# One tile's message in a relational graph layer: from two POOL additions to one strided DVE sum

## What was changed

The second tile's message is made on DVE by one reduction over the innermost of a rearranged view (four inputs, 256 elements apart); the first tile's message stays on POOL. The waits follow.

```diff
@@ -709,13 +709,13 @@
                 def at(ap):
                     return bass.IndirectOffsetOnAxis(ap=ap, axis=0)
 
-                def message(e, er, u):
-
-                    waits(pool, "pool", (prod_done, 2 * e + u + 1), (msg_ready, 2 * e + u))
-                    G.tensor_tensor(half[:, :], prod[:, u, 0:2 * D], prod[:, u, 2 * D:4 * D], op=ALU.add).then_inc(half_ready, 1)
-
-                    waits(pool, "pool", (half_ready, 2 * e + u + 1), (agg_done, 2 * e + u - 3))
-                    G.tensor_tensor(msg[:, er % 2, u, :], half[:, 0:D], half[:, D:2 * D], op=ALU.add).then_inc(msg_ready, 1)
+                def message(e, er):
+
+                    waits(pool, "pool", (prod_done, 2 * e + 1), (msg_ready, 2 * e))
+                    G.tensor_tensor(half[:, :], prod[:, 0, 0:2 * D], prod[:, 0, 2 * D:4 * D], op=ALU.add).then_inc(half_ready, 1)
+
+                    waits(pool, "pool", (half_ready, e + 1), (agg_done, 2 * e - 3))
+                    G.tensor_tensor(msg[:, er % 2, 0, :], half[:, 0:D], half[:, D:2 * D], op=ALU.add).then_inc(msg_ready, 1)
 
                 def gather_x(e, er):
 
@@ -761,7 +761,7 @@
                         gather_sum1(PAIRS, PAIRS)
                         read_table(PAIRS + 1, PAIRS + 1)
                         return
-                    message(e, er, 0)
+                    message(e, er)
                     if layer == 1:
                         if next_pair(g, 2):
                             gather_x(e + 2, er + 2)
@@ -771,7 +771,6 @@
                             gather_sum1(e + 1, er + 1)
                         if next_pair(g, 2):
                             read_table(e + 2, er + 2)
-                    message(e, er, 1)
 
                 all_steps(pool, step)
 
@@ -810,10 +809,16 @@
                 def product(e, u):
 
                     h = h_scaled[:, u, :].rearrange("p (b i) -> p i b", i=DB)
-                    waits(dve, "dve", (wexp_done, 2 * e + u + 1), (h_ready, e + 1), (half_ready, 2 * e + u - 1))
+                    waits(dve, "dve", (wexp_done, 2 * e + u + 1), (h_ready, e + 1), (half_ready, e) if u == 0 else (msg_ready, 2 * e))
                     V.tensor_tensor(prod[:, u, :].rearrange("p (i b o) -> p i b o", o=DB, i=DB),
                                     psum[3][:, :].rearrange("p (i b o) -> p i b o", o=DB, i=DB),
                                     h.unsqueeze(3).broadcast_to([P, DB, B, DB]), op=ALU.mult).then_inc(prod_done, 1)
+
+                def second_message(e, er):
+
+                    waits(dve, "dve", (prod_done, 2 * e + 2), (msg_ready, 2 * e + 1), (agg_done, 2 * e - 2))
+                    V.tensor_reduce(out=msg[:, er % 2, 1, :], in_=prod[:, 1, :].rearrange("p (i n) -> p n i", i=DB),
+                                    axis=AX.X, op=ALU.add).then_inc(msg_ready, 1)
 
                 def carry(e, er, u):
 
@@ -875,6 +880,8 @@
                         x_g = x_sb[:, r, :, :].rearrange("p q d -> p (q d)")
                         V.tensor_tensor(x_g, psum[2][:, :], x_g, op=ALU.add).then_inc(res_ready, 1)
                     if has_pair(g):
+                        second_message(e, er)
+                    if has_pair(g):
                         masks(e, er)
                     if known(g) and g == PAIRS:
                         carry(PAIRS - 1, PAIRS - 1, 1)
```

## What the kernel has to compute

```python
def rgcn_layer(x, src, dst, edge_type, W, root, bias):
    xj = x[src]
    out0 = x @ root + bias
    def body(out, inputs):
        r, Wr = inputs
        mask = (edge_type == r).astype(x.dtype)
        s = jax.ops.segment_sum(xj * mask[:, None], dst, num_segments=N)
        cnt = jax.ops.segment_sum(mask, dst, num_segments=N)
        h = s / jnp.maximum(cnt, 1.0)[:, None]
        hb = h.reshape(N, NUM_BLOCKS, d // NUM_BLOCKS)
        out = out + jnp.einsum('nbi,bio->nbo', hb, Wr).reshape(N, d)
        return (out, None)
    ...
h = relu(layernorm(x))
x = x + rgcn_layer(relu(rgcn_layer(h, ..., W1, root1, bias1)), ..., W2, root2, bias2)
```

## Where the time went without the edit

| | before |
|---|---|
| median of 3 runs | 3169.83 us (3169.21 to 3172.55) |
| profiled execution | 3174.23 us, span 3172.5 us |
| granted TensorE clock, mean | 0.991 of full |
| busy, of the span | PE 2691.4, DVE 2279.2, POOL 2198.2, ACT 1681.2 us |
| 200 to 1300 us (first stage) | PE 1027.71, DVE 822.40, ACT 673.40, POOL 663.15 us of 1100 |
| 1450 to 2500 us (second stage) | PE 915.14, DVE 799.34, ACT 505.46, POOL 812.17 us of 1050 |
| 2650 to 3150 us (third stage) | PE 427.77, DVE 315.98, ACT 307.47, POOL 412.93 us of 500 |

### Profiler output for the unedited kernel

The page is one execution under the profiler, slowest core; times in us unless marked ns, Lnnn a source line. Parts: engine busy times, 40 slices in busy tenths (PEclk is TensorE's granted clock), DMA queues, the critical chain, the costliest instruction groups (busy, mean ns, idle before and its releaser), DMA issues. The chain is left out here.

```text
span 3172.5 us, 68062 instructions
## 1 busy us (share of the span) xinstructions
PE 2691.4 (85%) x15942; PEld 2065.8 (65%) x16187; DVE 2279.2 (72%) x3605; ACT 1681.2 (53%) x3431; POOL 2198.2 (69%) x2209
## 2 busy tenths in 40 slices
PE   0299999999999999997888888888888877888887
PEld 0166666666666666675666666666666647888886
DVE  6677777777777777775777777777777765666665
ACT  0266666666666666664544444444454535666664
POOL 7366666565555656565777777777777767888886
PEclk9999999999999999999999999999999989999999
DMA  0344444444444444444555555555555545665664
GB/s 19 106 140 142 139 140 141 142 142 142 142 142 142 141 141 142 141 142 119 165 162 158 162 159 165 164 161 162 160 165 159 164 131 176 186 187 187 187 189 128
DMA packets 333159, 474.54 MB, mean 150 GB/s; under 512 B 72742, under 2 KB 263569, under 8 KB 332714
## 3 DMA queue, kind: packets, MB, share of 16 engines
q1 hardware_dynamic: 264114, 374.12, 36.2%
q0 software_dynamic: 68992, 99.82, 13.4%
HBM read 265.45 MB, written 209.94 MB: 150 GB/s over the span
## 5 line engine op out<-in xcount | busy, mean ns | idle before, releaser
L715 POOL TENSOR_TENSOR half<-prod 128x512 f32<-128x512 f32 x392 | 503.1, 1283 | 433.4 <-DVE prod L814 424.7
L814 DVE TENSOR_TENSOR prod<-banks,h_scaled 128x1024 f32<-128x1024 f32 x392 | 478.2, 1220 | 358.6 <-PE banks L1045 225.6
L912 ACT ACTIVATE hn<-x_sb,nnmr,nrstd 128x256 f32<-128x256 f32 x784 | 406.8, 597 | 0.8 <-DVE nnmr L801 0.8
L939 ACT ACTIVATE sums<-banks 128x256 f32<-128x256 f32 x392 | 148.3, 378 | 402.9 <-DVE msg L823 389.9
L718 POOL TENSOR_TENSOR msg<-half 128x256 f32<-128x256 f32 x392 | 286.3, 730 | 97.6 <-POOL half L715 76.5
L748 POOL DMA_INDIRECT h1in<-sum,idx_sum x196 | 305.6, 1559 | 53.8 <-issue 50.3
L1064 PE MATMUL banks<-msg,same_dst 128*128 128x256 f32 x784 | 263.2, 418 | 64.9 <-DVE msg L823 64.9
L846 DVE SCALAR_TENSOR_TENSOR o1T_lo<-banks,o1T_hi 128x1024 fp32r<-128x1024 f32 x196 | 240.0, 1225 | 93.1 <-ACT o1T_hi L931 92.9
L1025 PE MATMUL banks<-hT_hi,root_hi 128*128 128x512 f32 x784 | 285.4, 445 | 1.1 <-DVE hT_lo L838 1.1
L786 DVE BATCH_NORM_STATS2 nbn<-x_sb 128x6 f32<-128x512 f32 x392 | 259.0, 701 | 19.6 <-DMA x_sb<-in_x 13.7
L724 POOL DMA_INDIRECT xe<-in_x,ecol x196 | 191.8, 979 | 104.6 <-issue 62.2
(11 more groups left out here) (172 smaller groups left out, 6241.8 us busy)
## 6 DMA issues: line engine op xcount, KB each, us to landing
x_sb<-in_x SPq DMA_DIRECT2D x196, 512.0 KB
out<-x_sb SPq DMA_DIRECT2D x196, 512.0 KB, 2.8
sum<-sums SPq DMA_DIRECT2D x196, 256.0 KB, 3.0
p_src<-psrc_out SPq DMA_DIRECT2D x98, 256.0 KB
h1in<-p_src SPq DMA_DIRECT2D x98, 256.0 KB, 3.4
s1d<-sum SPq DMA_DIRECT2D x98, 256.0 KB, 3.0
s2d<-sum SPq DMA_DIRECT2D x98, 256.0 KB
etab<-edge_table SPq DMA_DIRECT2D x196, 32.0 KB, 2.0
```

What stands on the lines that cost most here:

```text
L715: G.tensor_tensor(half[:, :], prod[:, u, 0:2 * D], prod[:, u, 2 * D:4 * D], op=ALU.add).then_inc(half_ready, 1)
L814: V.tensor_tensor(prod[:, u, :].rearrange("p (i b o) -> p i b o", o=DB, i=DB), psum[3][:, :].rearrange("p (i b o) -> p i b o", o=DB, i=DB) ...
L912: last = A(hn[:, q, :], x_sb[:, r % 4, q, :], ACT.Relu, scale=nrstd[:, q:q + 1], bias=nnmr[:, q:q + 1])
```

## Expected

The second stage's loop through DVE's carry and PE was to bound the change: about 12.2 us a step, 0.6 or so more, 60 us over 98 steps, cut to 48, giving 3218 us, range 3180 to 3245.

## Measured

Run time went up by 10.1%.

The changed kernel takes 3489.31 us (median of 4 runs, 3486.24 to 3490.1) against 3169.52 us for the kernel before in the same measurement: ratio 1.1006, 95% interval 1.0987 to 1.1025. It is 320 us slower; forecast were 48 us.

What follows compares the result with a forecast made beforehand.

Steps and rivals of the forecast that it cites:

- Which loop of the second stage the sum enters: Second stage: sum lengthens the loop residual addition, masks, carry, aggregation, layers one and two, residual addition, 11.52 us before.
- The price of the sum: DVE, each step of the first two stages: the sum of 1024 inputs takes 1.22 us.
- PE's clock: PE in the second stage: no clock change was forecast; PE's aggregation already waited 0.62 us for the carry.
- The first stage: "I expect nothing": First stage: carry ends near 809.2, still ahead of PE's aggregation (809.98) and DVE's product; no change either way.
- POOL has nothing to give: Both stages: relieving POOL gains nothing; it mostly waits for DVE (first), the product waits for scaled rows (second).
- The arithmetic of the loop: Second stage: 11.52 us plus 1.22, less at most 0.54 of PE's relu wait, gives about 12.2 a step.
- the prediction's own pieces: Second-stage loop: 2.38 us to aggregation, 5.73 to the second layer's bias, 3.41 to residual addition; plus 1.22, less 0.54.

## Afterwards

### Why the prediction was wrong

The measured time is 3489 us against a forecast of 3218 us: right side, nearly seven times too small. It failed in three steps: a sum priced too low, the clock that was left out, and the first stage put at nothing. Point by point:

- **Which loop of the second stage the sum enters: right.** The prediction saw a loop of residual addition, masks, carry, PE's aggregation, both layers and the next residual addition, and put the sum into it. With the same sum moved behind the carry, DVE doing just as much, the kernel took 3226.8 us instead of 3489.3.
- **The price of the sum: mis-sized.** "I price the sum as DVE's other 1024-element instructions, 1.22 us." It took 1.91 us. The same reduction over four neighbouring elements took 1.21 us (one run), so the missing 0.70 us are the price of reading four elements that lie 256 apart. In time: with PE's wait filled, so that the clock held, the kernel took 3214.8 us with a sum of 1.25 us and 3324.9 us with one of 1.91 us, 110 us more, of which 46 us in the first stage. The kernel before had a row that seemed to speak for the lower price: DVE's statistics instruction reads its inputs in pairs 256 apart and takes 0.70 us for 512, hardly more than the 0.68 us of a contiguous addition with 512 outputs. Two places read in turn cost nothing there, four did in the reduction; whether it is their number or the kind of instruction was not tested. The Trainium skill, "SBUF — State Buffer", section "Door 1: The DMA port swizzle (why `[64,N]` ≈ `[32,N]`)", says that reads that leave a 16-byte line at each element pay a penalty. The reduction agrees with that (1.91 against 1.21 us), the statistics instruction does not.
- **A term that was missing: PE's clock.** This is the largest part of the loss. The prediction let PE, the engine of the matmuls, wait longer and took the rest of PE's step as it was. But a wait of 2.43 us in each step of the second stage brought the granted clock down to 0.50, 1.2 instead of 2.4 GHz, for 3 to 4 us behind it. With matmuls whose result is overwritten put into that wait and nothing else changed, the kernel took 3324.9 us: the second stage gave back 165.5 of the 271.6 us that it had grown by, and its mean clock went from 0.85 to 1.00. At the price that the prediction had for the sum the clock was a cost too: with the sum as two additions of 1.25 us together the kernel took 3270.2 us, and 3214.8 with the wait filled. The Trainium skill, "TensorE: Matmul & The Clock Gate", section "What's actually happening", says that the array's clock is gated by how busy the array has been. The trace agrees, with 0.50 behind the bare wait and 1.00 behind the one that was filled in part.
- **The first stage: "I expect nothing", wrong by 41.6 us.** The prediction held the end of the carry against PE's aggregation and DVE's product, and both did have room. It left out ACT, which copies the sums once the carry is done and only behind that makes the copy `psrc_out`, which frees the bank of PE's next bias product. PE waited 46.5 us in 98 waits for that copy, up to 0.78 us in the steps shown, against 1.6 us before. With a sum of 1.25 us or less the stage took 1283 to 1285 us, no more than the 1289.3 before; only 1.91 us ahead of the carry reached it. So this step of the prediction failed by the mis-sized sum and the neglected wait together.
- **POOL has nothing to give: nearly right.** With the second message left out altogether, the kernel took 3152.9 against 3173.7 us, 21 us less; the prediction had nothing here. In the first stage, where it had POOL mostly waiting, POOL was busy for 663.15 of 1100 us, and 5 of the 21 us fell there. In the second stage of the kernel before, the first tile's product waited for POOL's `half` in 35 steps between 1500 and 2500 us, 37.9 us in all, and not only for the scaled rows. That the 16 us which this stage gained come from there was not tested.
- **The arithmetic of the loop: right where its premises held.** It gave 12.2 us for a step of the second stage. With two additions of 1.25 us together in the sum's place and the wait filled so that the clock held at 1.00, steps were 12.00 us and the kernel took 3214.8 us, 40 us over the kernel before measured beside it; forecast were 48. The nearness is in part luck: the prediction's own pieces give 0.68 us more a step, 67 us over 98 steps, which it rounded to 60 and cut to 48 without a number. Measured were 0.48 us a step, as the stretch from aggregation to the second layer's bias fell by 0.69 us, to 5.04, and not by 0.54.

The main cause, outright: the sum on DVE delays the carry by 1.9 us in each second-stage step, and PE idles 2.43 us for it where it had idled 0.62. That idling costs twice, once as a longer loop (106 us in the second stage that stay with the clock kept up) and once as a halved clock behind the wait (165.5 us). The first stage adds 41.6 us by ACT's copy. These three make 313.2 of the 315.7 us by which the span grew.

### What to carry to other kernels

A wait added to the engine that does the matmuls has a second price, so ask of each step that gets longer how long that engine will idle in one piece, and whether its clock will survive; useless matmuls in the gap are a cheap test of it and gave back over half of the loss in both cases here (169 of 320 us, and 57 of the 97 that the sum cost as two additions). Before work is moved to an engine with idle time, place it in that engine's order where nobody waits for what stands behind it: the same sum cost 320 us ahead of the carry and 53 us behind it. And price a strided reduction from the same kind of instruction with the same innermost pattern, or assume that it's slower than its element count says.

### What the runs showed of the hardware

- With the sum as two additions the same wait of 1.8 us was followed by half rate in some steps and by full rate in others (0.50 and 1.00 in the two stretches read): 38 of 96 steps of the second stage took 13.5 to 13.7 us, the others about 12.0. A wait of 0.6 us, and ones of 0.94 and 1.17 us that came behind added matmuls, left the mean over the second stage's steps at 1.00, while with one of 2.43 us all 96 steps took 13.3 to 15.5 us, none the 12.66 us of a step at full clock, and the stage's mean was 0.85. At 1.8 us the outcome depended on more than the wait's length; what else, these runs don't tell.
- DVE's reduction of 1024 float32 inputs to 256 outputs took 1.21 us over neighbours and 1.91 us over elements 256 apart; two additions (0.68 and 0.43 us) did the same work in 1.25 us, with a semaphore between them.
